# A graph kernel's aggregate is cleared from ScalarE's queue, and the first trips' indices are loaded ahead of the weights

## The diff under test

The zero tile is gone: the six `AG` tiles become slices of one tile of 128 x 4608 floats, which GpSimd fills with zeros. ScalarE issues the load of `hrow_i` and, ahead of all its other work, the clears: 17 of them, each with up to 18,432 contiguous bytes in a partition, where there were 24 with four times 3,136 bytes. On SyncE the indices, radial and edge attributes of trips 0 and 1 are issued before the weights; the run marks of these trips, which depend on the graph's preparation, after their store. SyncE no longer waits for the weights to land.

```diff
--- before.py
+++ after.py
@@ -336,7 +336,6 @@
 
         ident = sb("ident", [128, 128])
         ones_k = sb("ones_k", [EP, EP])
-        zeros = sb("zeros", [128, 1, 784])
         dst_i = sb("dst_i", [EP, ET], i32)
         dst_f = sb("dst_f", [EP, ET])
         runs = sb("runs_sb", [EP, ET, 3])
@@ -437,7 +436,8 @@
 
 
         X = [sb(f"X{q}", [NP, T, XW]) for q in range(NBUF)]
-        AG = [sb(f"AG{q}", [NP, T, AW]) for q in range(NBUF)]
+        AGall = sb("AG", [NP, NBUF * T * AW])
+        AG = [AGall[:, q * T * AW:(q + 1) * T * AW].rearrange("p (t f) -> p t f", t=T) for q in range(NBUF)]
         XA = [sb(f"XA{q}", [NP, T]) for q in range(NBUF)]
         AGN = pair("AGN", [NP, T, F])
         XR = pair("XR", [NP, T * 32])
@@ -600,6 +600,8 @@
             scales += [(nwm[l][0:64, :], s32), (nwm[l][64:128, :], s64), (nwr[l][:, :], s32)]
 
         N_CLEAR = len(cleared)
+        Z_ROWS, Z_PER = AROWS // 128, NBUF * T
+        Z_DMAS = -(-Z_ROWS // Z_PER)
         N_LOAD = 16 * len(loads)
         PART = -(-len(later) // EBUF)
 
@@ -617,9 +619,6 @@
         def _(sp):
 
             sp.dma_start(dst_i[:, :], A["dst"].rearrange("(p t) -> p t", t=ET)).then_inc(g_load, 16)
-            sp.dma_start(hrow_i[:, :], A["dst"].rearrange("(a p t) -> t a p", a=1, t=ET)[0]
-                         .broadcast_to((EP, EP)), allow_slow_non_contiguous=True).then_inc(g_load, 16)
-
             dcol = A["dst"].rearrange("(p t) -> p t", t=ET)
             sp.wait_ge(w_zero, 1)
             sp.dma_start(edge_i[1:EP, 0:1], dcol[0:EP - 1, 0:1],
@@ -629,15 +628,6 @@
             sp.dma_start(edge_i[2:EP, 2:3], dcol[0:EP - 2, ET - 1:ET],
                          allow_slow_non_contiguous=True).then_inc(g_load, 16)
 
-            sp.wait_ge(w_zero, 1 + N_CLEAR)
-            for dst, src in loads:
-                sp.dma_start(dst, src, allow_slow_non_contiguous=True).then_inc(w_load, 16)
-
-            sp.wait_ge(w_dve, GRAPH_STEPS)
-            sp.dma_start(runs_d[:, :, :], runs[:, :, :]).then_inc(g_store, 16)
-            sp.dma_start(scix_d[:, :], scix[:, :]).then_inc(g_store, 16)
-            sp.wait_ge(g_store, 32)
-
             for l in range(4):
                 ph, rad = f"E{l}", LAYERS[l]["rad"]
                 es_v = ES[l].rearrange("(p g t) k -> g p (t k)", p=EP, t=T)
@@ -661,21 +651,34 @@
                 def load_radial(tr):
                     sp.dma_start(es_in[tr.b][:, 0:T * rad], es_v[tr.lin(1, 0)]).then_inc(S2["ldr"][tr.b], 16)
 
-                def load_attrs(tr):
+                def load_y(tr):
                     q = tr.q
                     sp.dma_start(y_in[q][:, :, :], y_v[tr.lin(1, 0)]).then_inc(S4["ldy"][q], 16)
+
+                def load_runs(tr):
+                    q = tr.q
                     sp.dma_start(kc[q][:, :, :], k_v[tr.lin(1, 0)]).then_inc(S4["ldy"][q], 16)
+
+                def load_attrs(tr):
+                    load_y(tr)
+                    load_runs(tr)
 
                 for g in range(2):
                     load_idx(Trip(0, g))
                     load_radial(Trip(0, g))
-                    load_attrs(Trip(0, g))
+                    load_y(Trip(0, g))
                 if l == 0:
 
-                    sp.wait_ge(w_load, N_LOAD)
-                    az = agg.rearrange("(p i) f -> p (i f)", p=128).rearrange("p (i k f) -> i p k f", k=4, f=784)
-                    for i in range(24):
-                        sp.dma_start(az[i], zeros[:, :, :].broadcast_to((128, 4, 784))).then_inc(z_store, 16)
+                    sp.wait_ge(w_zero, 1 + N_CLEAR)
+                    for dst, src in loads:
+                        sp.dma_start(dst, src, allow_slow_non_contiguous=True).then_inc(w_load, 16)
+
+                    sp.wait_ge(w_dve, GRAPH_STEPS)
+                    sp.dma_start(runs_d[:, :, :], runs[:, :, :]).then_inc(g_store, 16)
+                    sp.dma_start(scix_d[:, :], scix[:, :]).then_inc(g_store, 16)
+                    sp.wait_ge(g_store, 32)
+                for g in range(2):
+                    load_runs(Trip(0, g))
                 next_idx(Trip(0, 2))
                 sp.wait_ge(S["pe_ring"], ring_val(ph, l, Trip(0, 0), "e"))
                 load_radial(Trip(0, 2))
@@ -766,7 +769,7 @@
             gp.memset(edge_i[:, :], -1).then_inc(w_zero, 1)
             for t in cleared:
                 gp.memset(t[:, :], 0.0).then_inc(w_zero, 1)
-            gp.memset(zeros[:, :, :], 0.0).then_inc(w_zero, 1)
+            gp.memset(AGall[:, :], 0.0).then_inc(w_zero, 1)
             gp.memset(ident[:, :], 0.0).then_inc(w_zero, 1)
             gp.memset(ones_k[:, :], 1.0).then_inc(w_zero, 1)
             gp.memset(mhalf[:, :], -0.5).then_inc(w_zero, 1)
@@ -814,7 +817,7 @@
                     gp.sem_inc(go, 1)
                     if tr.g == 0 and l == 0:
 
-                        gp.wait_ge(z_store, 16 * 24)
+                        gp.wait_ge(z_store, 16 * Z_DMAS)
                         gp.sem_inc(go, 1)
                     for j in range(T):
                         gp.indirect_dma_start(agg[:, :], bass.IndirectOffsetOnAxis(ap=scid[b][:, j:j + 1], axis=0),
@@ -930,6 +933,13 @@
         @block.scalar
         def _(ac):
 
+            ac.dma_start(hrow_i[:, :], A["dst"].rearrange("(a p t) -> t a p", a=1, t=ET)[0]
+                         .broadcast_to((EP, EP)), allow_slow_non_contiguous=True).then_inc(g_load, 16)
+            ac.wait_ge(w_zero, N_CLEAR + 2)
+            az = agg.rearrange("(p i) f -> p (i f)", p=128)
+            for i in range(Z_DMAS):
+                lo, hi = i * Z_PER * AW, min((i + 1) * Z_PER, Z_ROWS) * AW
+                ac.dma_start(az[:, lo:hi], AGall[:, 0:hi - lo]).then_inc(z_store, 16)
             ac.wait_ge(w_zero, N_CLEAR + 1)
             ac.wait_ge(w_pe, 1)
             ac.copy(wvt[:, 0:96], psR[0:CS, 0, 0:96]).then_inc(w_act, 1)
```

## The program it belongs to

```python
msg_s = (s_n @ Ws_src)[src] + (s_n @ Ws_dst)[dst]
m1_s, m1_v = _cg_tp(msg_s, msg_v, y0, y1, *split(rbf @ W_rbf))
...
alpha = ex / (den[dst] + 1e-16)
agg = jax.ops.segment_sum(alpha * h, dst, num_segments=n)
out = node + concat([agg_s @ Wps, agg_v @ Wpv])
```

## Where the time went without the edit

| What | Before |
|---|---|
| median of three runs | 5574.11 us (5570.76 to 5581.68) |
| profiled execution, its own time | 5563.64 us |
| its span | 5561.8 us |
| busy: PE, DVE, POOL, ACT | 74%, 72%, 63%, 41% |
| written to DRAM, read from DRAM | 245.17 MB, 361.87 MB |
| clears of `agg` | 24 issues of 1568.0 KB, 19.2 us each to landing (median) |

### Profiler output for the unedited kernel

The page is one execution under the profiler, slowest core; times in us unless marked ns, Lnnn a source line. Parts: engine busy times, 40 slices in busy tenths (PEclk is TensorE's granted clock), DMA queues, the critical chain, the costliest instruction groups (busy, mean ns, idle before and its releaser), DMA issues.

```text
span 5561.8 us, 97015 instructions
## 1 busy us (share of the span) xinstructions
PE 4125.0 (74%) x19471; PEld 3062.5 (55%) x19471; DVE 4029.2 (72%) x14486; ACT 2297.7 (41%) x4802; POOL 3494.7 (63%) x4409
## 2 busy tenths in 40 slices
PE   1588888888856658878666667787566699997787
PEld 1466666666645554545455544554455555554665
DVE  2588888888869985454588875555688766665998
ACT  0233333333325553333244443333355544443777
POOL 2477777777734447888544447888565677775444
PEclk9677787778778778888755558888777699998999
DMA  5411111111118872222355542222477522223776
GB/s 173 150 35 36 36 36 35 34 35 36 36 53 230 233 203 53 53 54 53 102 165 170 166 132 54 55 55 55 133 213 214 170 59 61 60 61 97 235 235 207
DMA packets 760876, 594.36 MB, mean 107 GB/s; under 512 B 307759, under 2 KB 643135, under 8 KB 760720
## 3 DMA queue, kind: packets, MB, share of 16 engines
q1 hardware_dynamic: 603152, 449.29, 27.9%
q0 software_dynamic: 157568, 143.55, 11.0%
HBM read 361.87 MB, written 245.17 MB: 109 GB/s over the span
## 4 chain that ended last, share of the span: by engine, by line
DVE 34%; PE 20%; issue 16%; POOL 14%; DMA 7%; ACT 4%; SPq 3%; DVEq 1%; POOLq 1%; ACTq 0%
POOL agg L820 6%; PE ps L1142 5%; DVE nbs L1871 5%; DMA agg<-OUT,scid 3%; PE ps L1226 3%; DVE AGN L1818 3%; POOL G L790 3%; PE ps L1252 3%; DVE R L1847 3%; DVE nmv L1878 2%; PE ps L1314 2%; DMA es_in<-in_edge_attr 2%; DVE R L1859 2%; SPq L678 2%; PE ps L1256 2%
## 5 line engine op out<-in xcount | busy, mean ns | idle before, releaser
L820 POOL DMA_INDIRECT agg<-OUT,scid x800 | 1043.0, 1304 | 326.7 <-issue 259.6
L1532 DVE TENSOR_TENSOR PR<-ps,WT 128x500 f32<-128x500 f32 (+1 forms) x500 | 329.8, 676 | 703.8 <-PE ps L1314 683.2
L1371 PE MATMUL ps<-nwm,WT 128*128 128x128 f32 (+1 forms) x3136 | 612.1, 356 | 185.7 <-DVE R L1847 181.6
L1371 PEld LDWEIGHTS ps<-nwm,WT 128*128 128x128 f32 x3136 | 543.0, 251 | 277.9 <-DVE R L1847 233.7
L1252 PE MATMUL ps<-rb,PR 128*125 128x193 f32 (+2 forms) x1600 | 547.3, 430 | 94.8 <-ACT O L1013 43.0
L790 POOL DMA_INDIRECT G<-tab_a,gidx x400 | 516.0, 1290 | 136.1 <-issue 127.6
L790 POOL DMA_INDIRECT Y<-in_x,gidx x300 | 414.3, 1381 | 208.7 <-issue 208.7
L874 POOL TENSOR_TENSOR nrs<-nrs,mhalf 128x4 f32<-128x4 f32 x392 | 411.5, 1050 | 71.8 <-POOL nrs L873 71.8
L1142 PE MATMUL ps<-ident,es_in 125*16 125x125 f32 (+2 forms) x800 | 156.4, 333 | 336.1 <-DMA es_in<-in_edge_attr 331.6
L1871 DVE BATCH_NORM_STATS2 nbs<-R 128x6 f32<-128x160 f32 x1568 | 393.9, 314 | 13.5
L949 ACT ACTIVATE WT<-ps 128x500 f32<-128x500 f32 (+1 forms) x500 | 293.0, 586 | 256.9 <-PE ps L1226 256.9
(11 more groups left out here) (255 smaller groups left out, 10196.0 us busy)
## 6 DMA issues: line engine op xcount, KB each, us to landing
X<-tab_a SPq DMA_DIRECT2D x196, 322.0 KB, 3.6
agg<-zeros SPq DMA_DIRECT2D x24, 1568.0 KB, 19.2
AG<-agg SPq DMA_DIRECT2D x98, 384.0 KB, 3.1
tab_a<-Y SPq DMA_DIRECT2D x100, 322.0 KB, 4.5
AG<-agg SPq DMA_DIRECT2D x98, 328.0 KB, 4.4
AG<-agg SPq DMA_DIRECT2D x98, 324.0 KB, 3.9
AG<-agg SPq DMA_DIRECT2D x98, 322.0 KB, 3.3
X<-tab_b SPq DMA_DIRECT2D x98, 322.0 KB, 4.2
```

The source lines that it names most:

```text
L820: gp.indirect_dma_start(agg[:, :], bass.IndirectOffsetOnAxis(ap=scid[b][:, j:j + 1], axis=0), OUT[b][:, j, :], None, bounds_check=AROWS - ...
L1371: pe.matmul(NPO[b][:, j // 2, o + 32:o + w], NT[b][:, j * NP:(j + 1) * NP], nwm[l][:, :], start=l < 3, stop=True, skip_group_check=l == 3)
```

## Expected

Ahead of and in the first edge stage the kernel was taken as bound by transfers, not arithmetic. 42.8 us recovered less about 20 gave 23 us, or 5551 us; predicted 5550 us, 5502 to 5574 in eight cases of ten.

## Timing with the edit

New time over old: 0.9979, so close to no change.

The changed kernel took 5562.11 us (median of 10 runs, 5550.17 to 5569.42), the kernel before 5573.66 us (10 runs, 5566.02 to 5581.68): 11.55 us less, a ratio of 0.9979 with a 95% interval of 0.9969 to 0.9988, that is 7 to 17 us less (0.0012 and 0.0031 of 5573.66 are 6.7 and 17.3). The profiled execution took 5561.53 us, its span 5559.7 us.

A forecast was written before the change was run, and what follows sets the result against it.

The forecast's parts named there:

- The bubble ahead of the third trip: Third trip's indices wait behind the 24 clears on SyncE's queue; removing this was to recover 42.8 us.
- the steady pace of 58.55 us for two trips: Time two later trips need, 205.93 to 264.48; set against 101.36 us from first to third normalisation, excess 42.8 us.
- the first trip's start: Weights share the DMA engines with the clear, so the first normalisation comes at 120 to 135, 15 to 30 us later.
- about 20: Loss in us from the later first normalisation, taken off the 42.8 us, leaving 23 us.
- the 93 loads: Weight loads beside the clear, at 2.3 us each like the first trip's gathers, outlast it; most land at 105 to 125.
- The 19.62 us stall: On SyncE's queue at L625, probably caused by one load; without it the weights are issued from about 7, not 21.97.
- the weights slip through: Small loads pass the clear unhindered, first normalisation near 70, 35 us more gained, about 5496 us; no chance of its own.
- starve until about 150 us: Larger clear transfers hold the weights, first trip 58 us later, about 5590 us; slower in all 0.08.
- ScalarE's hold in issuing: ScalarE, issuing the clears, may be held up as long as the weights, which were to land at 105 to 125.

## Looking back

### Why the prediction was right in direction and wrong in size

**What was measured and its main cause.** The kernel became 11.55 us faster (ratio 0.9979, 0.9969 to 0.9988), where 23 to 24 us were forecast. The gain comes from SyncE's queue, and the clear's move takes a part of it back. Moving the load of `hrow_i` (a row of destinations in 4-byte pieces) alone to ScalarE's queue gave 15.9 us, loading the first trips' indices ahead of the weights alone gave 8.1 us, and both together, with the clears left on SyncE's queue, 28.05 us (5546.45 us beside 5574.5 us). Adding the clear's move, which makes the whole change, leaves 11.55 us of it: the move costs about 16 us there. About 5 us of this are the move itself, a difference not clear of the noise: with the clears on ScalarE's queue in rows of 3,072 bytes, about as long as before, the kernel took 5551.46 us. The rest, about 11 us, came with the rows of 18,432 bytes. Made alone in the kernel before, with those rows, the move costs 40 us: the load of `hrow_i`, still on SyncE's queue, then holds that queue for 109.85 us instead of 19.62 us.

**Why the clear's move costs.** The clear keeps the transfer engines filled for 90 to 106 us wherever it stands (78.5 to 183.2 us in the kernel before, 26.8 to 120.8 us in the changed one). In the kernel before, and with only the reordering, the first two trips ran beside it: about 50 us of work (97.80 to 149 us on VectorE) that needs few transfers. Issued first, on ScalarE's queue, it runs beside the weights instead, which are transfers themselves. TensorE's first operation, which needs them all, came at 125.43 us, right after the clear, and at 54.20 us where the clear came behind the weights. While the clear ran, each weight load held SyncE's queue about 1.4 us on average instead of about 0.5 us, and the last took 27.23 us from issue to landing. The Trainium skill, in "DMA: Bandwidth & Descriptors", section "Issuing engines are not separate DMA queues", says that transfers started by different engines end on the same 16 transfer engines and interleave there. The trace agrees: on a queue of their own the clears still slowed the weights on the other, 1.4 us against 0.5 us. At the third trip the first trip's delay is nearly made up, since without the clear's move that trip waits 66 us for its rows: its variance reduction comes at 183.15 us in the changed kernel and at 176.48 us with the reordering alone, 6.7 us apart. The other 9 to 10 us of the move's cost arise behind the third trip, and with the large rows alone (with the shorter ones the third trip comes 4.9 us and the end 5.0 us after that of the reordering); no run shows their cause.

**The bubble ahead of the third trip.** The forecast was that it goes, and that its 42.8 us are recovered, because no clear stands ahead of that trip's indices any more. It went: first to third normalisation took 50.6 us instead of 101.4 us. The recovered part was undersized, 50.7 us, because the comparison was the steady pace of 58.55 us for two trips, and the first two are faster (25.5 and 25.2 us).

**The step that failed: the first trip's start.** The forecast put the first normalisation at about 120 to 135 us, and took "about 20" us off for it. It came at 137.08 us, 32.5 us later than the 104.57 us of the kernel before. That the weights land near the clear's end was right (forecast 105 to 125, measured 125.4), but the term was too small by 12.5 us: 20 us stand for weights that land at about 111 us, ahead of the clear's end, and they landed behind it. The reason given, that the 93 loads would each take 2.3 us as the first trip's gathers did beside the old clear, does not hold: there are 89, GpSimd issues those gathers every 1.5 us, and the loads left their queue at 1.4 us each and were all issued by 99.5 us, 21 us before the clear's last row ended. What held the last ones until 125.4 us goes with the clear's large rows: with rows six times shorter they landed at 97.7 us, 36 us ahead of the clear's end. The clear also began late: with `hrow_i` ahead of it on ScalarE's queue its first row started at 26.8 us, and at 11.7 us where `hrow_i` stayed on SyncE's queue; what the kernel takes with `hrow_i` behind the clears was not run. By these two terms the third trip is 50.7 - 32.5 = 18.2 us earlier, as the trace shows (201.40 to 183.15 us).

**What the sum left unpriced.** The 19.62 us stall was put down to `hrow_i`, rightly: without that load on the queue the edge column took 0.53 us. But its removal was counted only as an earlier issue of weights that then wait for the clear; that it was the largest gain of the three, 15.9 us when made alone, was not seen. Crediting the gain to the clear's move was the wrong reason: with only the reordering a bubble of 66 us stayed ahead of the third trip, and that kernel was faster than the changed one.

**From 18.2 us to 11.55 us.** The forecast took all that is won at the third trip to be won at the end, since the stages run one after another. In the five other kernels measured, each with a part of the change or with shorter clear rows, this holds within about 3 us: the third trip's lead and the measured difference are 15.0 and 15.9, 6.9 and 8.1, 24.9 and 28.1, 20.0 and 23.0, -41.0 and -40.1 us. In the changed kernel it failed by 6.7 us: 18.2 us lie just outside the interval of 7 to 17 us. This loss stands in the median of ten runs, so it is hardly the chance of the one execution that was traced; in the five others the time behind the third trip is 1 to 3 us shorter than in the kernel before, in the changed kernel alone it is longer. Where it arises was not settled. In the traces the edge stage from the third trip's to the last trip's variance reduction took 1365.8 us in the changed kernel, the longest of the seven, 1355.2 us in the kernel before, and 1356.3 to 1363.5 us in the five others; but that execution of the kernel before was 10 us faster than its median, so the traces do not size it, and its cause stays open.

**The other ways.** That the weights slip through and land near 55 us under the clear did not happen (125.4 us), nor that they starve until about 150 us. ScalarE's hold in issuing, named as a second limit, ended at 75 us and was not the last wait in the changed kernel. With the clear's rows cut from 18,432 to 3,072 bytes it was: the weights were there at 97.7 us, but ScalarE was held until 121.1 us, and the first trip gained 4.7 us.

### What to carry to other kernels

Where a long bulk transfer has to run once, choose what runs beside it: work that is already loaded, not the loads that the first work waits for; another queue does not take it out of their way. Before moving a large transfer, look down the queue for a small one that holds it: one load of 4-byte pieces cost this kernel 15.9 us. And an engine that also computes should not issue a transfer longer than its queue takes: ScalarE was held here for 64.37 us, until about half of the clear had moved, and with shorter rows for 110.21 us.

### What the runs showed of the hardware

- A load of 61 KB in 125 x 125 separate elements of 4 bytes held the next issue on its queue for 19.62 us alone and for 109.85 us beside the clears on the other queue. Ahead of the clears on their own queue it held back their first row until 26.8 us; without it that row started at 11.7 us.
- Rows six times shorter hardly raised the weights' pace beside the clear (1.33 us each on average instead of 1.43 us), but the last weights landed 4.8 us after their issue had ended instead of 25.9 us. The shorter rows moved the clear more slowly, 394 GB/s against 427 GB/s between 60 and 80 us, and held ScalarE, which issued them, 110.21 us instead of 64.37 us.
- The trips of edge stage 0 come in two lengths. The stretches of two trips in a row in the changed kernel (columns: PE, weight loads, DVE, ACT, POOL busy, granted clock, transfer share, GB/s):

```profile
183.15:211.00 27.85, 22.06 (x120) 17.43 (x119) 25.00 (x85) 10.22 (x18) 21.22 (x14) 0.87 0.20 43
211.00:241.70 30.70, 27.05 (x121) 21.09 (x120) 24.69 (x85) 10.22 (x18) 19.93 (x14) 0.72 0.19 39
```

VectorE does the same work in both (25.00 and 24.69 us); TensorE, busy for 79% of the first stretch, has a mean granted clock of 0.87 of 2.4 GHz in it and of 0.72 in the second, so more of the second ran at 1.2 GHz. TensorE is busy 5 us longer there, and the trip is 2.9 us longer. Of the 47 intervals from the third trip's to the last's, 19 in the kernel before and 23 in the changed one were longer than 29.3 us.
